# Local attention and feed-forward layer on one core: the second stage with and without a loop on the engines

## The diff under test

The loop and the two written-out ends become one Python loop over all steps, so that each engine's program has every step as instructions of its own, with the counts and addresses as constants. The operations, their order, the tiles and the waits are the same.

```diff
         def p2_loop(engine, step, first=2, last=BLOCKS + 5):

-            for n in range(first, UNROLL):
-                step(n, n % UNROLL)
-            with engine.Fori(1, BLOCKS // UNROLL - 1) as t:
-                for u in range(UNROLL):
-                    step(UNROLL * t + u, u)
-            for n in range(BLOCKS - UNROLL, last):
+            for n in range(first, last):
                 step(n, n % UNROLL)
```

## What the kernel has to compute

```python
x = x + attn(layernorm(x))    # q = xWq, k = xWk, v = xWv; softmax over |i-j| <= 64; out Wf + bf
x = x + ffn(layernorm(x))     # xW + b + x(up_aux @ lora_up @ lora_down @ down_aux)
```

## Where the time went without the edit

| | us |
|---|---|
| median of 3 runs | 532.16 |
| lowest, highest | 530.99, 533.7 |
| the profiled execution, its own time | 531.74 |
| its span in the trace | 529.9 |
| TensorE busy with matmuls | 502.3 (95%) |
| VectorE, GpSimd, ScalarE busy | 422.3, 387.1, 360.0 |

### Its profile

How to read it: one execution, slowest core, us unless ns; L and a number is a source line. 1 busy time by engine, 2 the same in 40 slices (tenths; PEclk the granted TensorE clock), 3 DMA queues, 4 the chain that set the end, 5 groups by cost and what they waited for, 6 DMA issues and landing times.

```text
span 529.9 us, 16484 instructions
## 1 busy us (share of the span) xinstructions
PE 502.3 (95%) x4700; PEld 339.1 (64%) x4700; DVE 422.3 (80%) x1115; ACT 360.0 (68%) x787; POOL 387.1 (73%) x852
## 2 busy tenths in 40 slices
PE   2999899869999999999999999999999999999995
PEld 1455445436777667777777776777777777777763
DVE  6788788657888878888888888888888888888852
ACT  2566666656777767777777777777777777777762
POOL 1467677665777777788788777877887787788863
PEclk9999999979999999999999999999999999999999
DMA  8489998598546555564646556565655556662211
GB/s 242 141 248 276 304 299 295 166 263 174 146 123 139 133 128 137 122 146 111 148 110 151 119 141 135 123 155 116 159 119 140 140 133 146 132 153 67 65 34 40
DMA packets 144898, 81.09 MB, mean 153 GB/s; under 512 B 101818, under 2 KB 130272, under 8 KB 144864
## 3 DMA queue, kind: packets, MB, share of 16 engines
q1 hardware_dynamic: 144711, 80.65, 59.7%
q10 hardware_dynamic: 153, 0.04, 0.0%
HBM read 56.12 MB, written 23.76 MB: 151 GB/s over the span
## 4 chain that ended last, share of the span: by engine, by line
PE 78%; issue 5%; POOL 4%; SPq 3%; DVE 3%; DMA 3%; ACT 2%; ACTq 0%; POOLq 0%; DVEq 0%
PE bank L481 13%; PE pvbank L585 10%; PE qbank L570 10%; PE bank L500 10%; PE pvbank L520 10%; PE pvbank L527 7%; PE bank L506 4%; PE qbank L419 4%; PE qbank L555 3%; PE qbank L576 2%; DMA xt<-in_x 2%; SPq L328 2%; POOL qp L900 2%; PE qbank L563 1%; POOL rs L890 1%
## 5 line engine op out<-in xcount | busy, mean ns | idle before, releaser
L818 DVE TENSOR_REDUCE mx<-bank 128x3 f32<-128x432 f32 x372 | 194.8, 552 | 14.1 <-PE bank L481 8.1
L678 ACT ACTIVATE pm<-bank 128x512 f32<-128x512 f32 x256 | 145.4, 599 | 15.2 <-PE bank L500 10.8
L481 PE MATMUL bank<-kg,qs 113*128 113x144 bf16 x992 | 114.0, 227 | 0.9 <-DVE mx L818 0.7
L481 PEld LDWEIGHTS bank<-kg,qs 113*128 113x128 bf16 x992 | 79.3, 98 | 36.3 <-issue 19.6
L500 PE MATMUL bank<-qs,kg 116*128 116x256 bf16 x512 | 78.3, 274 | 2.3 <-DMA qs<-mt 1.3
L570 PE MATMUL qbank<-wcen,x2T 128*128 128x256 f32 x256 | 69.6, 394 | 0.9 <-ACT x2T L709 0.9
L833 DVE STREAM_TRANSPOSE ot<-pvbank 128x512 f32<-128x512 f32 x64 | 45.9, 717 | 29.5 <-PE pvbank L527 29.5
L585 PE MATMUL pvbank<-wf,onT 128*128 128x256 f32 x256 | 69.0, 392 | 0.5 <-ACT onT L719 0.5
L520 PE MATMUL pvbank<-pm,vm 128*32 128x256 f32 x1024 | 67.3, 382 | 0.1
L696 ACT COPY qs<-qin 96x1024 f32<-96x1024 f32 x64 | 66.1, 1033 | 0.0
L419 PE MATMUL qbank<-xnT,wq 128*128 128x512 f32 x128 | 63.5, 621 | 0.0
(11 more groups left out here) (81 smaller groups left out, 854.9 us busy)
## 6 DMA issues: line engine op xcount, KB each, us to landing
qin<-q_scratch SPq DMA_DIRECT2D x96, 256.0 KB, 4.1
q_scratch<-qp SPq DMA_DIRECT2D x16, 768.0 KB
vm<-v_scratch SPq DMA_DIRECT2D x64, 144.0 KB, 2.6
xt<-in_x SPq DMA_DIRECT2D x16, 512.0 KB, 5.9
xr<-in_x SPq DMA_DIRECT2D x32, 256.0 KB, 3.0
out_y<-ob SPq DMA_DIRECT2D x32, 256.0 KB, 2.5
kt<-k_scratch SPq DMA_DIRECT2D x96, 24.0 KB
k_scratch<-kp SPq DMA_DIRECT2D x16, 96.0 KB
```

The lines of the kernel that those rows point to most:

```text
L481: mm = pe.matmul(tile[:, (i - first) * GWIN:(i - first + 1) * GWIN], qs[0:KMASK, u % RING, g, 8 * hp:8 * hp + 8].rearrange("k h q -> k (h ...
L678: act.activation(pm[:, par, 2 * j:2 * j + 2].rearrange("p g c -> p (g c)"), tile[:, :], ACT.Exp, scale=SCALE).then_inc(s_ex, 1)
L818: dve.tensor_reduce(mx[:, par, first:past], score_bank(n, j)[:, 0:(past - first) * GWIN].rearrange("p (k c) -> p k c", c=GWIN), AX.X, ALU. ...
```

## Expected

TensorE was taken to bound the kernel, so only the loop's cost could go: 4.4 us from five turns plus about 1.6 from the first, 532.16 - 6.0 = 526.2 us, range 524.0 to 529.3.

## Measured

| | before, us | after, us |
|---|---|---|
| median (four runs of each, side by side) | 532.9 | 524.99 |
| lowest, highest | 530.99, 533.7 | 524.59, 525.73 |
| the profiled execution, its own time | 531.74 | 525.73 |
| its span | 529.9 | 523.9 |

What follows compares the result with a forecast made beforehand.

Steps and rivals of the forecast that it cites:

- TensorE sets the pace: In mid-loop TensorE is busy 49.98 of 50 us; matmuls stay unchanged, so only what the loop adds can be gained.
- The price of the loop: Steps 8 to 55 take 305.93 us against 299.1 at 6.231 us a step, so the loop costs 6.8 us.
- the 6.0 us forecast: Whole expected gain: 4.4 us from the last five turns plus about 1.6 from the first, taken off 532.16 us.
- The split: The loop's 6.8 us divided in two: 2.4 us in the first turn, 4.4 us in the other five.
- the loop's last five turns: They take 253.68 us against 249.25; the 4.4 us excess, register arithmetic and branches, was expected back in full.
- the first turn's: Steps 8 to 15: 2.4 us over written-out steps, SyncE issuing query loads one after another; about 1.6 expected back.
- Code loading: Stage 2 brings in six times the code; late arrivals could add 28 us, about 554 us; slower given 0.10.

## Looking back

### Why the prediction was right, and which step missed

The main cause of the gain is that two engines no longer compute counts and addresses in the step: TensorE, whose every looped step is 0.07 us longer plus about 0.2 us per turn, and SyncE, whose register work ahead of each of eleven transfers makes a store of maxima that TensorE waits for come late (in one step, with the loop kept on SyncE alone, 9.53 us behind the store before it; 7.65 us with everything written out). Steps 8 to 55 went from 305.93 us to 299.10, 6.83 us less. With the loop put back on TensorE alone they took 303.27 us, on SyncE alone 304.21, on the other three engines together 299.79.

- That TensorE sets the pace and only the loop's addition to a step can be won: right. The written-out pace of 6.231 us a step, read from the end of the trace of before, is the pace of the whole stage after.
- The price of the loop, 6.8 us over steps 8 to 55: right, 6.83 us went. That the spans of the two profiled executions differ by just the 6.0 us forecast is chance: step 8 began 0.89 us later after the change. The medians, 532.9 and 524.99 us, differ by 7.9 us; the runs of before spread over 2.7 us, and where the 1.1 us beyond the loop's 6.8 come from is open.
- The split: the prediction put 4.4 us of the loop's last five turns down to register arithmetic and the branch, without naming an engine. With the loop on TensorE alone, those turns cost 252.82 - 249.25 = 3.6 us, so most of it is TensorE's. But the cost there is not the branch in the main: with turns of 24 steps in place of eight on TensorE, plain steps stayed at 6.30 us with no branch near.
- The term that was mis-sized is the first turn's, put down to SyncE: of 2.4 us only 1.6 were expected back, "since SyncE still has to catch up after stage 1". All 2.4 came back; steps 8 to 15 take 49.85 us like any eight others. Nor was it SyncE's alone: with the loop on TensorE alone the first turn is 0.6 us longer than eight written-out steps, on SyncE alone 1.0, on the other three 0.3. The queue's row that the reading rested on, 1.58 us at line 328, is a load of keys, not of queries as the prediction says, and it is 1.0 us longer than the other loads of that step (0.58 to 0.61). SyncE's trouble was not a matter of catching up. With its loop alone the late store lengthened one step in every four to the end of the loop (5.1 us in all); with the same loop and the loads of keys spread over two steps 0.1 us was left. The missing 0.8 us are of the size of the distance between 526.2 and the measured 524.99, but so is the spread of the runs.
- What the prediction did not see: the 4.2 us that the loop costs on TensorE alone and the 5.1 us on SyncE alone do not add up to 6.8. In the kernel before, TensorE's matmuls wait for the store of maxima twice, both times in the first turn; with the loop on SyncE alone they wait for it eight times, in each of the first five turns. The reading is that TensorE's longer steps gave SyncE the time that it needs after the first turn, so that most of SyncE's cost stayed hidden behind TensorE's; the loop on just these two engines was not run. Constants everywhere but on SyncE exposed that cost: with only SyncE in the loop the kernel took 531.47 us, a ratio to before of 0.9996 (0.9965 to 1.0026). With the loop on TensorE alone the ratio was 0.9937. The whole gain needed constants on both.
- Code loading, the prediction's way to a slower kernel: the loss did not happen. The code queues moved 37 packets instead of 16 on one and 36 instead of 18 on the other, and steps 8 to 55 keep to 6.22 to 6.24 us. What costs is the jump, not the length: a jump back over 24 steps made TensorE's branch last 4.84 us, over eight steps 0.22. The Trainium skill, "Runtime: NRT & Kernel Launch", section "Instruction fetch mechanics", says that straight code is fetched ahead while the current page runs, and that a taken branch to a target outside the window held must wait for a transfer; the even steps and the branch of 4.84 us agree with that. It gives TensorE's store of instructions as 2048; a turn of eight steps has 1,173 in the records of before, and 24 steps have three times that.

### What to carry to other kernels

If part of a loop is already written out at its ends, compare the two paces in the trace: the difference times the steps is what the loop costs, and here it was within 0.1 us of what came. Before taking the loop away from one engine, ask which other engine's looped work may hide in the time that it gives back; here either of two loops alone kept more than half of the cost. Where a queue of issues between two urgent transfers is longer than a step, spread the bulk loads over several steps: with SyncE's loop kept, spreading the loads of keys over two was worth 5.0 us in steps 8 to 55.

### What was not expected of the hardware

- A loop body on TensorE can be too long: at turns of eight steps the branch back took 0.22 us, at turns of 24 steps 4.84 us, and the standstill was followed by 4 us at a granted clock of 0.50. Together one jump cost 7.0 us. TensorE's code queue moved 16 packets during the second turn of 24 steps and none during the last five turns of eight.
- On SyncE an issue itself is no shorter with constants (0.60 us for a load of keys, 0.58 to 0.60 with registers). What goes is the register work between two issues: two loads of keys start 0.67 to 0.80 us apart with registers and 0.64 with constants.
- On TensorE, 108 register instructions in a turn of eight steps, some 13 a step, cost only 0.07 us in a plain step, all of it at the one place where three computed waits stand in a row, and about 0.2 us more at each turn.
